# Attention scores as three rounded products, softmax sums applied in the output projection, and an attention stage written without loops

**Profiler page.** The page is one execution under the profiler, slowest core; times in us unless marked ns, Lnnn a source line. Parts: engine busy times, 40 slices in busy tenths (PEclk is TensorE's granted clock), DMA queues, the critical chain, the costliest instruction groups (busy, mean ns, idle before and its releaser), DMA issues.

```text
span 1656.7 us, 32336 instructions
## 1 busy us (share of the span) xinstructions
PE 1544.6 (93%) x8710; PEld 1248.1 (75%) x8711; DVE 1137.0 (69%) x2485; ACT 754.0 (46%) x2298; POOL 425.0 (26%) x471
## 2 busy tenths in 40 slices
PE   4999999978999999979999989999999999999998
PEld 3566666646777777768888878888788887878886
DVE  2667767776488888867777767777777767443354
ACT  2135656642456555544444444444444444323331
POOL 3012222226266666622221221222122211010000
PEclk9899999998999999989999999999999999999999
DMA  6324675337443456437877876787778786434421
GB/s 203 146 71 157 215 257 200 101 121 240 140 128 96 127 155 198 142 111 230 274 252 251 280 227 237 232 282 231 272 241 280 232 288 198 148 109 135 136 73 51
DMA packets 208829, 309.27 MB, mean 187 GB/s; under 512 B 19827, under 2 KB 159635, under 8 KB 204004
## 3 DMA queue, kind: packets, MB, share of 16 engines
q1 hardware_dynamic: 173284, 193.00, 36.7%
q0 software_dynamic: 24528, 84.78, 15.7%
q10 hardware_dynamic: 10928, 30.54, 4.7%
HBM read 249.79 MB, written 58.46 MB: 186 GB/s over the span
## 4 chain that ended last, share of the span: by engine, by line
PE 84%; issue 5%; DVE 4%; ACT 3%; DMA 2%; SPq 1%; POOL 1%; ACTq 0%; DVEq 0%; POOLq 0%
PE ps L1086 15%; PE ps L1068 7%; PE ps L1077 7%; PE ps L1069 7%; PE ps L915 5%; PE ps L1013 4%; PE ps L1015 4%; PE ps L1014 4%; PE ps L1122 4%; PE ps L1123 4%; PE ps L1124 4%; PE ps L1088 3%; PE ps L939 2%; PE ps L941 2%; PE ps L940 2%
## 5 line engine op out<-in xcount | busy, mean ns | idle before, releaser
L779 ACT ACTIVATE p_all<-p_all,negmax 128x544 f32<-128x544 f32 x256 | 191.7, 749 | 347.6 <-DVE negmax L1526 347.5
L1086 PEld LDWEIGHTS ps<-stage,cache 128*128 128x128 f32 x2048 | 251.2, 193 | 74.5 <-DVE stage L1543 27.6
L1086 PE MATMUL ps<-stage,cache 128*128 128x128 f32 x2048 | 278.7, 279 | 26.1 <-issue 15.9
L1526 DVE CUSTOM_DVE_ANT_0 p_all<-ps,mask_all 128x544 f32<-128x544 f32 x256 | 185.2, 723 | 29.2 <-DVE mask_all L1517 8.9
L1068 PE MATMUL ps<-cache,q_all 128*128 128x288 f32 x512 | 169.2, 412 | 0.7 <-ACT stage L745 0.7
L1013 PE MATMUL ps<-w_hi,x_hi 128*128 128x512 f32 x384 | 158.6, 413 | 6.1 <-DVE x_lo L1453 5.1
L1077 PE MATMUL ps<-ident,p_all 128*128 128x128 f32 x1024 | 154.7, 274 | 2.5 <-DVE p_all L1534 2.5
L1379 DVE TENSOR_TENSOR w_lo<-cache,w_hi 128x1024 fp32r<-128x1024 f32 x94 | 114.6, 1220 | 59.5 <-ACT w_hi L640 57.7
L1069 PE MATMUL ps<-cache,q_all 128*128 128x256 f32 x512 | 153.8, 382 | 0.0
L1543 DVE COPY stage<-ps 128x256 f32<-128x256 f32 x256 | 108.3, 423 | 66.1 <-PE ps L1078 58.1
L1015 PE MATMUL ps<-w_hi,x_lo 128*128 128x512 f32 x384 | 151.1, 393 | 0.0
(11 more groups left out here) (232 smaller groups left out, 3137.6 us busy)
## 6 DMA issues: line engine op xcount, KB each, us to landing
cache<-in_k_pages SPq DMA_DIRECT2D x512, 128.0 KB
cache<-in_experts SPq DMA_DIRECT2D x16, 1536.0 KB, 7.2
rope_dram<-stage SPq DMA_DIRECT2D x80, 256.0 KB, 2.5
q_all<-rope_dram SPq DMA_DIRECT2D x32, 512.0 KB
arena<-o_dram SPq DMA_DIRECT2D x30, 448.0 KB, 3.9
routed_dram<-arena ACTq DMA_DIRECT2D x47, 256.0 KB, 2.0
wstage<-in_wqkv SPq DMA_DIRECT2D x11, 1024.0 KB, 5.4
o_dram<-acc ACTq DMA_DIRECT2D x4, 2048.0 KB, 10.5
```

What stands on the lines that cost most here:

```text
L779: nc.scalar.activation(p_sb[n % RING][:, :], p_sb[n % RING][:, :], ACT.Exp, bias=negmax[:, n % RING:n % RING + 1], scale=-1.0, accum_out=r ...
L1086: mm(bank(6)[:, 0:P], v_sb[slot][:, c, hk * D:(hk + 1) * D], pt_sb[n % 2][:, c * P:(c + 1) * P], start=c == 0, stop=False)
L1526: nc.vector.tensor_tensor_reduce(out=p_sb[n % RING][:, :], in0=ps[n % 2][:, FIRST:FIRST + LK], in1=mask[slot][:, :], scale=1.0, scalar=3.0 ...
```

**Old kernel.**

- time, median of 3 runs: 1663.8 us (1660.77 to 1665.88)
- the profiled execution: 1658.78 us, span in the trace 1656.7 us
- TensorE (PE) busy: 1544.6 us, 93%
- VectorE (DVE) busy: 1137.0 us, 69%
- ScalarE (ACT) busy: 754.0 us, 46%
- GpSimd (POOL) busy: 425.0 us, 26%
- first and last exponential of the attention: 723.6 us, 1425.7 us
- multiply by the inverse sum, VectorE, 128x544: x256, 505 ns each
- idle of PE before L1086 with nothing to wait for ("issue"): 15.9 us in 32 places
- idle of PE before L1086, waiting for a copy of VectorE (L1543): 8.5 us in 4 places

**Computes.**

```python
k_all = jnp.concatenate([kc, k], axis=1)          # 512 cached + 32 new keys
scores = jnp.einsum('bqhd,bkhd->bhqk', q, k_all) * SCALE
scores = jnp.where(valid[:, None, None, :], scores, -1e+30)
probs = jax.nn.softmax(scores, axis=-1)
o = jnp.einsum('bhqk,bkhd->bqhd', probs, v_all)
return jnp.einsum('bse,de->bsd', o.reshape(bsz, seqlen, HQ * D), Wo)
```

**Patch.** Scores: ScalarE rounds queries and keys to fp32r (`query_high`, `key_high`), VectorE subtracts the rounded keys from the keys in place (`key_low`), GpSimd does the same for the queries (`query_low`), and TensorE adds three fp32r products in place of one in fp32. `RING` is 4. The probabilities are no longer divided by their sums; the sums of a group (32 columns) are transposed, inverted, stored to DRAM, and multiplied into the outputs ahead of the projection. The attention of all engines is written out without hardware loops; GpSimd reads its row numbers from `value_rows` directly.

```diff
 # TensorE
             def scores(n, slot, hk):
-                st, keys = ps[n % 2], k_sb[slot][:, :, hk * PSIZE:(hk + 1) * PSIZE]
-                mm(st[:, FIRST:512], q_sb[slot][:, hk, :], keys[:, 0:NPP // 2 + 1], start=True, stop=True)
-                last = mm(st[:, 512:FIRST + LK], q_sb[slot][:, hk, :], keys[:, NPP // 2 + 1:], start=True, stop=True)
+                st, half = ps[n % 2], NPP // 2 + 1
+                k_hi, k_lo = key_hi[n % RING], key_lo[:, slot, :, hk * PSIZE:(hk + 1) * PSIZE]
+                q_hi, q_lo = query_hi[slot][:, hk, :], query_lo[:, slot, hk, :]
+                for to, high, low in ((st[:, FIRST:512], k_hi[:, 0:half * PSIZE], k_lo[:, 0:half]),
+                                      (st[:, 512:FIRST + LK], k_hi[:, half * PSIZE:LK], k_lo[:, half:])):
+                    mm(to, q_hi, high, start=True, stop=False)
+                    mm(to, q_lo, high, start=False, stop=False)
+                    last = mm(to, q_hi, low, start=False, stop=True)
                 last.then_inc(scores_done, 1)
             def p_transpose(i, n):
-                pe.wait_ge(p_ready, i + 1)
+                pe.wait_ge(exp_done, i + 1)
...
+            def sums_transpose(parity):
+                transpose(bank(7)[0:STEPS, 0:P], rowsum[:, parity * STEPS:(parity + 1) * STEPS], ident[:, :]).then_inc(sums_turned, 1)
...
                     if n + 2 < STEPS or not final:
                         ja, hka = divmod(n + 2, HK)
-                        if hka == 0:
-                            pe.wait_ge(kq_in[ja % 2], g * (2 * KQ_DMA) + (ja // 2 + 1) * KQ_DMA)
+                        if hka % (HK // 2) == 0:
+                            pe.wait_ge(query_lo_done, (g * BG + ja) * 2 + (hka // (HK // 2) + 1))
+                        pe.wait_ge(key_lo_done, i + 3)
                         pe.wait_ge(masked_max, i + 1)
...
-            with pe.Fori(1, G - 1) as g:
-                attention_group(g)
+            for g in range(1, G - 1):
+                attention_group(g, g % 2)
 # ScalarE
+            def query_high(slot, half, landed=None):
+                if landed is not None:
+                    act.wait_ge(q_in[slot], landed)
+                part_of = slice(half * NQ_BLK // 2, (half + 1) * NQ_BLK // 2)
+                nc.scalar.activation(query_hi[slot][:, part_of, :], q_sb[slot][:, part_of, :], ACT.Copy).then_inc(query_hi_done, 1)
+            def key_high(m, n, landed=None, first=False):
+                slot, hk = n // HK % 2, n % HK
+                if landed is not None:
+                    act.wait_ge(kq_in[slot], landed)
+                if not first:
+                    act.wait_ge(scores_done, m - (RING - 1))
+                nc.scalar.activation(key_hi[n % RING][:, :].rearrange("p (c k) -> p c k", k=PSIZE),
+                                     k_sb[slot][:, :, hk * PSIZE:(hk + 1) * PSIZE], ACT.Copy).then_inc(key_hi_done, 1)
+            def split_ahead(i):
+                b, hk = divmod(i + RING, HK)
+                if b < NB:
+                    if hk < 2:
+                        query_high(b % 2, hk, (b // 2 + 1) * DMA if hk == 0 else None)
+                    key_high(i + RING, (i + RING) % (2 * HK), (b // 2 + 1) * K_DMA if hk == 0 else None)
...
                     pt_out(g * STEPS + n, n)
-                    exponential(g * STEPS + (n + 2), n + 2)
+                    exponential(g * STEPS + (n + 1), n + 1, s if n + 1 < STEPS else 1 - s)
+                    split_ahead(g * STEPS + n)
 # VectorE
-            def normalise(i, n):
-                dve.wait_ge(exp_done, i + 1)
-                nc.vector.reciprocal(rowsum[:, n % RING:n % RING + 1], rowsum[:, n % RING:n % RING + 1]).then_inc(sum_inverse, 1)
-                dve.wait_ge(sum_inverse, i + 1)
-                nc.vector.tensor_scalar(p_sb[n % RING][:, :], p_sb[n % RING][:, :], rowsum[:, n % RING:n % RING + 1], None,
-                                        ALU.mult).then_inc(p_ready, 1)
+            def key_low(m, n):
+                slot, hk = n // HK % 2, n % HK
+                keys = slice(hk * PSIZE, (hk + 1) * PSIZE)
+                dve.wait_ge(key_hi_done, m + 1)
+                nc.vector.tensor_tensor(key_lo[:, slot, :, keys], k_sb[slot][:, :, keys],
+                                        key_hi[n % RING][:, :].rearrange("p (c k) -> p c k", k=PSIZE), ALU.subtract)\
+                    .then_inc(key_lo_done, 1)
+            def scale_head(h, s, landed):
+                dve.wait_ge(head_in[s], landed)
+                nc.vector.tensor_tensor(o_raw[s], o_raw[s], scale_raw[s], ALU.mult).then_inc(head_scaled, 1)
...
                     pt_part(i, n, first and n < 2)
-                    if n + 1 < STEPS or not final:
-                        normalise(i + 1, n + 1)
+                    if n + 3 < STEPS or not final:
+                        key_low(i + 3, n + 3)
                     if n + 2 < STEPS or not final:
...
                         mask_max(i + 2, n + 2, ja % 2, first and n + 2 < RING)
 # GpSimd
+            def query_low(b, slot):
+                for half in range(2):
+                    pool.wait_ge(query_hi_done, b * 2 + (half + 1))
+                    part_of = slice(half * NQ_BLK // 2, (half + 1) * NQ_BLK // 2)
+                    nc.gpsimd.tensor_tensor(query_lo[:, slot, part_of, :], q_sb[slot][:, part_of, :], query_hi[slot][:, part_of, :],
+                                            ALU.subtract).then_inc(query_lo_done, 1)
```

More of the change, by code:

```diff
@@ L63 @@
 LORA_SCALING = 32 / LR
+STEPS = BG * HK
 THETA, EPS = 10000.0, 1e-6
@@ L157, in build @@
         wo_raw = [a[:, (G - 1) * P:HEAD_RAW] for a in head_raw]
+        scale_raw = [arena[:, 8960 + s * (G - 1) * P:8960 + (s + 1) * (G - 1) * P] for s in range(2)]
+        last_scale = arena[:, 10752:10752 + HQ * P].rearrange("p (h t) -> p h t", h=HQ)
+        inverse_t = arena[0:STEPS, 15360:15360 + P]
+        key_hi = [part(f"key_hi{i}", 10752 + i * LK, [P, LK]) for i in range(RING)]
+        query_hi = [part(f"query_hi{s}", 10752 + RING * LK + s * NQ_BLK * P, [P, NQ_BLK, P]) for s in range(2)]
         y_hi, y_lo = part("y_hi", 8192, [P, KC, T]), part("y_lo", 12288, [P, KC, T])
@@ L274, in build @@
         v_in = [sem(f"v_in{s}") for s in range(2)]
-        mask_ready, scores_done, masked_max, exp_done, sum_inverse, p_ready, pt_done, pt_dve, pt_act, pv_done, ot_ready, y1_done, y1_ready = map(
-            sem, ("mask_ready", "scores_done", "masked_max", "exp_done", "sum_inverse", "p_ready", "pt_done", "pt_dve", "pt_act",
+        query_hi_done, query_lo_done, key_hi_done, key_lo_done = map(
+            sem, ("query_hi_done", "query_lo_done", "key_hi_done", "key_lo_done"))
+        q_in = [sem(f"q_in{s}") for s in range(2)]
+        sums_turned, inverse_ready, inverse_stored, last_in, head_scaled, last_scaled = map(
+            sem, ("sums_turned", "inverse_ready", "inverse_stored", "last_in", "head_scaled", "last_scaled"))
+        mask_ready, scores_done, masked_max, exp_done, pt_done, pt_dve, pt_act, pv_done, ot_ready, y1_done, y1_ready = map(
+            sem, ("mask_ready", "scores_done", "masked_max", "exp_done", "pt_done", "pt_dve", "pt_act",
                   "pv_done", "ot_ready", "y1_done", "y1_ready"))
@@ L312, in expert_columns, with load_scale @@
             return wexp[:, bass.ds(slot, 1), first:last].rearrange("p o n -> p (o n)")
+        def load_scale(queue, h, s):
+            of = (inverse_dram[h:h + 1, 0:G - 1, :] if isinstance(h, int) else inverse_dram[bass.ds(h, 1), 0:G - 1, :])
+            queue.dma_start(scale_raw[s], of.rearrange("o g t -> o (g t)").to_broadcast([P, (G - 1) * P])).then_inc(head_in[s], DMA)
         def half_columns(part, half):
@@ L449, in _, with load_sequence @@
                 sp.wait_ge(rstored[s], ROPE_BLK * G // 2 * DMA)
-            def load_sequence(b, j, after):
+            def load_sequence(b, slot, after):
                 pages = page_numbers(b)
                 sp.wait_ge(scores_done, after)
-                load_new(b, j % 2)
-                load_keys(j % 2, pages, 0, NPP)
+                load_new(b, slot)
+                load_keys(slot, pages, 0, NPP)
                 sp.wait_ge(pv_done, after)
[L457 to L463, removed]
+                load_new_values(b, slot)
+            for b in range(2, NB):
+                load_sequence(b, b % 2, (b - 1) * HK)
             def load_head(h, s):
@@ L472, in load_head @@
                 sp.dma_start(wo_raw[s], wo_of).then_inc(head_in[s], DMA)
+                load_scale(sp, h, s)
             for h in range(2, 4):
                 load_head(h, h % 2)
+            sp.wait_ge(inverse_stored, (G + 1) * (BG * DMA))
+            for quarter in range(4):
+                heads_of = slice(quarter * HQ // 4, (quarter + 1) * HQ // 4)
+                sp.dma_start(last_scale[:, heads_of, :],
+                             inverse_dram[heads_of, G - 1, :].unsqueeze(0).to_broadcast([P, HQ // 4, P])).then_inc(last_in, DMA)
             sp.wait_ge(pv_done, G * STEPS)
```

(147 more changed lines are left out.)

21 lines of the change are left out of this document (13 added, 8 removed).

**Effect.** Slower: a run takes 2.8% more time than it did.

| | before | changed |
|---|---|---|
| time, median | 1664.28 us (4 runs) | 1710.87 us (4 runs, 1709.53 to 1715.23) |
| ratio, 95% interval | | 1.0284 (1.0258 to 1.0311) |
| span of the profiled execution | 1656.7 us | 1707.7 us |
| start to the first exponential | 723.6 us | 729.7 us |
| first to last exponential | 702.1 us | 706.1 us |

The change makes the kernel slower by 2.8%. Of the 51.0 us that the profiled span grew by, 40.9 us lie behind the last exponential, in the output projection; the attention took 4.0 us more where it was to take some 40 us less.

A forecast was written before the change was run, and what follows sets the result against it. TensorE was taken to set the pace in the attention stage. Terms of -31 us (steps), -12 us (loop turns) and +4 us (projection delay) summed to -39 us, giving 1624 us, range 1596 to 1668.

The forecast's parts named there:

- the division's way through memory: Normaliser's way through memory and into the last group, ahead of the output projection: claimed to delay the projection about 4 us.
- The saving of 0.12 us in each step, 31 us in all: Attention: fp32r scores save 0.16 to 0.24 us, part lost to exposed probability copies; 0.12 us a step, 256 steps, 31 us.
- the forecast of 0.68 to 0.76: TensorE's time in us for a step's six fp32r score products: 0.68 by columns alone, 0.76 if weight loads add a little.
- the 2.45 that was forecast: Length in us of an ordinary attention step after the change, against 2.58 before.
- The 12 us of the loop turns: Attention: removing the hardware loops saves the refill at their turns, some 12 us.
- The load of VectorE and ScalarE: Attention step: subtraction about 0.7 us on VectorE, key rounding 0.6 us on ScalarE; each engine about 2.1 to 2.2 us.
- The prediction's strongest case for a slower kernel: Attention: late rounding on engines over 85% full stretches the step to about 2.75 us, time near 1700 us; slower given 0.15.

**Why the prediction was wrong.**

The forecast was 1624 us, 39 us faster; the kernel took 1710.87 us, 47 us slower than 1664.28.

**The step that failed: the division's way through memory "delays the projection by about 4 us".** This is the main cause of the slower time. With the loading and multiplying of the factors left out, all else as changed, the kernel took 1671.56 us: the factors cost about 38 us. In the trace, TensorE stood for 30.3 us before the last token group of the first head. The prediction had counted the way through memory; the inverse, its store and the issue of the loads are 6 us. It had not counted what the load carries. A factor for each head and token, laid out for 128 partitions, is 2.10 MB in rows of 512 bytes, and it moved at 75 GB/s, 28 us. With only the first quarter waited for, the wait was 11.7 us, but later heads then waited longer. The other 8.5 us (12.1 against 3.6 us) came at the ninth head, where other loads had been put in the queue; 5 us of it stayed when the factors were gone (8.8 us). TensorE also came back from its long idle at a granted clock of 0.51, the lower level (1.2 GHz), so that its first nine products came every 0.43 us instead of 0.226, some 2 us.

**The saving of 0.12 us in each step, 31 us in all: the mechanism was there, the size was not.** The scores fell from 0.92 to 0.77 us, 0.01 us outside the forecast of 0.68 to 0.76. The lower end of that forecast does not follow from its own rate: 3 x 544 columns at 0.44 ns are 0.72 us, so the saving could be 0.20 us at most and was 0.15. The step fell by 0.01 to 0.02 us only. The prediction saw that the scores hide the copies of the transposed probabilities, and left 0.04 to 0.12 us for it; it was 0.14: the value products waited 0.07 us for a copy of 32 rows, and then, since they had waited, their first weight load was no longer hidden, another 0.07 us. With that one wait moved in front of the last value product the step was 2.44 us, the 2.45 that was forecast.

**The 12 us of the loop turns were 9, and something took their place.** The long steps at the turns (8.0 + 3.9 and 5.6 us, 9 us in excess) are gone. In their stead the sixth step of a group took up to 11.1 us, 30 us in excess over seven groups. The change rounds the keys on ScalarE four steps ahead, where TensorE had needed them two steps ahead, and the 2 MB store of the group before runs beside their load: ScalarE waited 18.5 us for them. It then issues four small stores for the factors, 2.9 us, before it turns to its copies. TensorE's 6.9 us of idle in the longest of these steps were followed by 3.7 us at a granted clock of 0.50. With the large store spread over the group the kernel took 1691.53 us, about 18 us less. Together with the earlier value products it took 1678.60 us, 34 us less.

**A gain that was not forecast.** Before, the step in which VectorE also forms a mask took 3.23 us, because the mask made the maximum late, the exponential waited for it on ScalarE, and the copies that TensorE needs stood behind the exponential. With no division behind it the exponential is now computed one step ahead in place of two, from a maximum that is already there, and this step is 2.57 us: 31 x 0.66 = 20 us. That is two thirds of what the late keys cost, and a large part of why the attention ended only 4.0 us longer. This is read from the two traces; no run tries it alone.

**The load of VectorE and ScalarE was forecast rightly.** The subtraction took 745 ns (0.7 us said) and the rounding 640 ns (0.6 said). The prediction's strongest case for a slower kernel was that these two engines, nearly full, would stretch the step to 2.75 us and the time to about 1700 us. The ordinary step stayed at 2.57 us. That the time came near 1700 us all the same is chance.

With all three costs taken away together (no factors in the projection, store spread, value products early) the kernel took 1640.13 us, 1.4% less than before the change. So the rest of the change brings a gain, which the three costs had hidden. It is a bound rather than the worth of a finished kernel, as that kernel does not divide at all, and no run separates the rounded products, the straight code and the moved exponential. Some 21 us of waits are left in its attention.

**Left open.** The first exponential came 6.1 us later in the changed kernel, and 3.6 to 7.2 us later in all six kernels of the experiments; part of this arises in stages that the change does not touch (the projection of queries and keys begins 3.5 us later). No run looked for the cause. Nor was it tried why a broadcast in rows of 512 bytes is so slow, where rows of 512 bytes without a broadcast moved at 320 GB/s and a broadcast in rows of 3,584 bytes at 251 GB/s.

**What to carry to other kernels.**

When a scaling is put off to a later stage, work out the shape in which its factors must arrive there: 16 KB of factors that have to stand in 128 partitions are a load of 2.10 MB, and it starts only when the last value is known. Look at the rows of such a load too: at the 251 GB/s of the broadcast in long rows the 2.10 MB would take 8.4 us in place of 28, an estimate that no run tried. When one engine's share of a step shrinks, look for what it was hiding, since the next wait may be a few hundredths away, and a wait also exposes the weight load behind it. And a buffer that is read two steps earlier needs its load two steps earlier too: ask what runs on the queues just then.

**What the runs showed of the hardware.**

- Loads that broadcast 512-byte rows to 128 partitions moved 2.10 MB at 75 GB/s with no other traffic, while in the slices of the page that lie in the attention 199 to 289 GB/s were moved. The Trainium skill, page "DMA: Bandwidth & Descriptors", section "Specifications", gives 512 bytes as the least transfer for line rate. The load of a head's outputs, in rows of that size, moved at 320 GB/s; the broadcast in rows of that size did not come near it, and there the measurement decides.
- Products of 288 and 256 columns in fp32r came 0.13 and 0.12 us apart with a weight load before each: 0.77 us for three passes over 544 columns against 0.92 us in fp32.
- After 30.3 us of idle TensorE's first nine products of 512 columns came every 0.43 us at a granted clock of 0.51, and then every 0.23 us at 1.00.
- Each small store of the factors kept ScalarE for 0.7 us while it issued it (four in 2.90 us), and its next copy waited for that. In the kernel before, the two loads of a head took it about 0.4 and 0.6 us to issue.
